# Eight rows of softmax maxima: four small DMAs a unit in place of TensorE products and a VectorE copy

## The edit

The "neg" entries are gone from the schedule, with their products, their ring slots and their VectorE copies. Every unit now ends its maxima with one small reduction into its own column block of mx, and SyncE then issues four DMAs of 128 maxima each, from 128 partitions of mx into 128 places of the one row of QB. The first score product of a unit waits for these four. The sign moves into KP, whose rows from NEG_ROW on are set to -1 instead of 1. SyncE issues the key loads of unit u + 2 behind the row of unit u, and the weight loads go from SyncE to GpSimd. The scheduler knows the row as 2.6 us after the last reduction.

```diff
@@ schedule()
-    maxima = [e for u in range(len(ORDER)) for e in pieces(u) + [("neg", u)]]
+    maxima = [e for u in range(len(ORDER)) for e in pieces(u)]
+    row_load = 2.6
...
-            if e[0] == "max":
-                max_end[e[1]] = t["dve"] + 0.2
-            elif e[0] == "neg":
-                neg_row[e[1]] = t["dve"] + hop
+            if e[0] == "max" and e == pieces(e[1])[-1]:
+                t["dve"] += 0.15
+                neg_row[e[1]] = t["dve"] + row_load
...
@@ tiles
-        mx = sb("mx", [P, 2, HMT, NEG_ROW + 1], f32r)
-        identr = sb("identr", [P, P], f32r)
+        mx = sb("mx", [P, len(ORDER), HMT], f32r)
...
@@ SyncE
+            def load_row(u):
+
+                g, j = ORDER[u]
+                if u == 0:
+                    sp.wait_ge(q_set, 2 * HG)
+                sp.wait_ge(m_ready, u + 1)
+                for t in range(HMT):
+                    blocks = slice(HBLOCKS * j + MB * t, HBLOCKS * j + MB * (t + 1))
+                    sp.dma_start(QB[NEG_ROW:NEG_ROW + 1, g, blocks, :, :].rearrange("o b h i -> o (b h i)").bitcast(f32),
+                                 mx[:, u, t:t + 1].bitcast(f32)).then_inc(row_loaded[u], 16)
+
             spread_first(0)
             spread_first(1)
-            spread_for(1)
             spread_first(2)
             spread_first(3)
-            for u in range(2, len(ORDER)):
-                spread_for(u)
-            for dst, src, done in ((w12[:, :, :].rearrange("p a n -> p (a n)"), w12_in, w12_loaded),
...
-                sp.dma_start(dst, src).then_inc(done, 16)
+            for u in range(len(ORDER)):
+                load_row(u)
+                spread_for(u + 2)
...
@@ TensorE
-                elif kind == "neg":
-
-                    if ORDER[u][1]:
-                        pe.wait_ge(m_ready, sum(j for _, j in ORDER[:u + 1]))
-                    else:
-                        pe.wait_ge(ring_used, RING_INDEX[pieces(u)[-1]] + 1)
-                    for t in range(HMT):
-                        last = nc.tensor.matmul(tile[0:NEG_ROW + 1, t * P:(t + 1) * P], mx[:, u % 2, t, :], identr[:, :],
-                                                start=True, stop=True)
...
                 if kt == 0:
-                    pe.wait_ge(ring_used, RING_INDEX["neg", u] + 1)
+                    pe.wait_ge(row_loaded[u], 16 * HMT)
...
@@ GpSimd
-                nc.gpsimd.memset(KP[NEG_ROW:P, g, :].bitcast(f32), 1.0).then_inc(kp_ones, 1)
+                nc.gpsimd.memset(KP[NEG_ROW:P, g, :].bitcast(f32), -1.0).then_inc(kp_ones, 1)
...
             key_ones(2)
             key_ones(3)
             pool.wait_ge(kp_ones, G - 1)
+
+            for dst, src, done in ((w12[:, :, :].rearrange("p a n -> p (a n)"), w12_in, w12_loaded),
...
+                pool.dma_start(dst, src).then_inc(done, 16)
...
@@ VectorE
-                    dst = mpart[:, u, at, k0 // PIECE:k0 // PIECE + 1] if j else mx[:, u % 2, at, NEG_ROW:]
-                    nc.vector.tensor_reduce(dst, tile[:, 0:keys], AX.X, ALU.max).then_inc(ring_used, 1)
-                    if e == pieces(u)[-1] and j:
+                    parts = mpart[:, u, at, 0:1 + j]
+                    nc.vector.tensor_reduce(parts[:, k0 // PIECE:k0 // PIECE + 1], tile[:, 0:keys], AX.X,
+                                            ALU.max).then_inc(ring_used, 1)
+                    if e == pieces(u)[-1]:
                         dve.wait_ge(ring_used, n + 1)
-                        nc.vector.tensor_reduce(mx[:, u % 2, :, NEG_ROW], mpart[:, u, :, :], AX.X,
+                        nc.vector.tensor_reduce(mx[:, u, :], mpart[:, u, :, 0:1 + j], AX.X,
                                                 ALU.max).then_inc(m_ready, 1)
-                elif kind == "neg":
-                    g, j = ORDER[e[1]]
-                    row = QB[NEG_ROW:NEG_ROW + 1, g, HBLOCKS * j:HBLOCKS * (j + 1), :, :]
-                    nc.vector.tensor_scalar(
-                        row.rearrange("p b h i -> p (b h i)"), tile[NEG_ROW:NEG_ROW + 1, 0:HMT * P], -1.0, None,
-                        ALU.mult).then_inc(ring_used, 1)
```

More of the change, by code:

```diff
@@ L100, in schedule @@
     pe, dve, act = [], [], []
-    maxima = [e for u in range(len(ORDER)) for e in pieces(u) + [("neg", u)]]
+    maxima = [e for u in range(len(ORDER)) for e in pieces(u)]
+    row_load = 2.6
     turns = []
     slots, banks = [0.0, 0.0], [0.0] * SRING
-    exp_end, pv_end, max_end, neg_row = {}, {}, {}, {}
+    exp_end, pv_end, neg_row = {}, {}, {}
     st = pv = mx_at = ring = copied = 0
@@ L130, in schedule @@
             e = maxima[mx_at]
-            ready = slots[ring % 2] if e[0] == "max" else max(slots[ring % 2], max_end[e[1]] + hop)
-            found.append((ready, "max"))
+            found.append((slots[ring % 2], "max"))
         if st < len(STEPS) and st - pv < PRING:
@@ L160, in schedule @@
             e = turns.pop(0)[1] if kind == "turn" else maxima[mx_at]
-            cost, work = 0.22, 0.62 if kind == "max" else 0.4
+            cost, work = 0.22, 0.4
             if kind == "max":
                 mx_at += 1
-                if e[0] == "max":
-                    diagonal = e[3] + e[4] == MKEYS * (e[2] + 1)
-                    cost, work = 0.005 + 0.000417 * e[4] + 0.107 * diagonal, 0.065 + 0.00104 * e[4]
+                diagonal = e[3] + e[4] == MKEYS * (e[2] + 1)
+                cost, work = 0.005 + 0.000417 * e[4] + 0.107 * diagonal, 0.065 + 0.00104 * e[4]
             t["pe"] = start + cost
@@ L312, in block_kernel @@
         w12_loaded, h1_loaded, h2_loaded, w3_loaded = (sem(f"{n}_loaded") for n in ("w12", "h1", "h2", "w3"))
-        nhalf_set, warm_set, ones_set, mx_zero, select_zero, select_set = (
-            sem(n) for n in ("nhalf_set", "warm_set", "ones_set", "mx_zero", "select_zero", "select_set"))
+        nhalf_set, warm_set, ones_set, select_zero, select_set = (
+            sem(n) for n in ("nhalf_set", "warm_set", "ones_set", "select_zero", "select_set"))
+        row_loaded = [sem(f"row_loaded{u}") for u in range(len(ORDER))]
         stats_done, aggr_done, var_done, rstd_done, nmr_done, xn_vector, xn_scalar = (
@@ L685, in _ @@
             for n, quad in ((0, 0), (1, 1), (0, 2)):
-                nc.scalar.activation(select[:, n, :, quad * QUAD:(quad + 1) * QUAD], by_group, ACT.Copy)
-            nc.scalar.activation(identr[:, :], const("ident"), ACT.Copy).then_inc(select_set, 1)
+                last = nc.scalar.activation(select[:, n, :, quad * QUAD:(quad + 1) * QUAD], by_group, ACT.Copy)
+            last.then_inc(select_set, 1)
             x_norm_half(1)
@@ L775, in _ @@
             nc.gpsimd.memset(V[:, :, :, D:VW], 1.0).then_inc(v_ones, 1)
-            nc.gpsimd.memset(mx[:, :, :, :].bitcast(f32), 0.0).then_inc(mx_zero, 1)
             def key_ones(g):
-                nc.gpsimd.memset(KP[NEG_ROW:P, g, :].bitcast(f32), 1.0).then_inc(kp_ones, 1)
+                nc.gpsimd.memset(KP[NEG_ROW:P, g, :].bitcast(f32), -1.0).then_inc(kp_ones, 1)
             pool.wait_ge(v_ones, 1)
-            pool.wait_ge(mx_zero, 1)
             key_ones(1)
@@ L792, in _ @@
             pool.wait_ge(kp_ones, G - 1)
+            for dst, src, done in ((w12[:, :, :].rearrange("p a n -> p (a n)"), w12_in, w12_loaded),
+                                   (h1[:, :, :], h1_in.rearrange("(k p) n -> p k n", p=P), h1_loaded),
+                                   (h2[:, :, :], h2_in.rearrange("(k p) n -> p k n", p=P), h2_loaded),
+                                   (w3[:, :, :], w3_in.rearrange("(k p) n -> p k n", p=P), w3_loaded),
+                                   (wo[:, :], wo_in, tail_loaded),
+                                   (bo[:, :], bo_in, tail_loaded),
+                                   (s3[:, :], s3_in.broadcast_to([P, C]), tail_loaded)):
+                pool.dma_start(dst, src).then_inc(done, 16)
             def split(n):
@@ L883, in k_sum @@
                 nc.vector.tensor_tensor(K1[:, cols], K1[:, cols], K2[:, cols], ALU.add).then_inc(k_summed, 1)
-            nc.vector.memset(KP[NEG_ROW:P, 0, :].bitcast(f32), 1.0).then_inc(kp0_ones, 1)
+            nc.vector.memset(KP[NEG_ROW:P, 0, :].bitcast(f32), -1.0).then_inc(kp0_ones, 1)
             def x_moments(k):
@@ L1002, in entry @@
                                             ALU.subtract).then_inc(ring_used, 1)
-            dve.wait_ge(mx_zero, 1)
             for e in DVE_ORDER:
```

## The program it belongs to

```python
def _softmax(x, axis=-1):
    return jax.nn.softmax(x, axis=axis)
...
        scores = jnp.einsum('bhqd,bhkd->bhqk', q, k) * scale
        causal = jnp.triu(jnp.full((t, t), -jnp.inf, dtype=x.dtype), k=1)
        scores = scores + causal
        attn = jax.nn.softmax(scores, axis=-1)
        out = jnp.einsum('bhqk,bhkd->bhqd', attn, v)
...
        h = jax.nn.silu(_tlin(x, w1_w, w1_s)) * _tlin(x, w2_w, w2_s)
        h = jax.nn.gelu(_tlin(h, h1_w, h1_s), approximate=False)
        h = jax.nn.gelu(_tlin(h, h2_w, h2_s), approximate=False)
        return _tlin(h, w3_w, w3_s)
...
    x = x + _layernorm(_L0_attn_ref(_layernorm(x, axis=-1), ...), axis=-1)
    x = x + _layernorm(_L0_ffn_ref(_layernorm(x, axis=-1), ...), axis=-1)
```

## Where the time went without the edit

| what | value |
|---|---|
| time, median of 3 runs | 144.56 us (144.15 to 147.12) |
| span of the profiled execution, slowest core | 145.2 us |
| its cores | 139.5 to 145.2 us |
| PE busy | 121.2 us, 83% |
| DVE busy | 88.4 us, 61% |
| ACT busy | 71.7 us, 49% |
| POOL busy | 50.0 us, 34% |
| attention, first to last score product of the second kind | 41 to 115 us |

### Its profile

One profiled execution on the slowest core, in us unless ns is written; L12 is line 12 of the kernel. 1 busy time (PEld: TensorE's weight loads), 2 busy tenths in 40 slices (PEclk: granted clock), 3 DMA queues, 4 the chain that ended last, 5 costly groups with the idle time before them and its releaser, 6 DMA issues.

```text
span 145.2 us, 3395 instructions; the slowest of 8 cores (139.5 to 145.2 us)
## 1 busy us (share of the span) xinstructions
PE 121.2 (83%) x1333; PEld 85.6 (59%) x1333; DVE 88.4 (61%) x191; ACT 71.7 (49%) x167; POOL 50.0 (34%) x48
## 2 busy tenths in 40 slices
PE   6518279687888799999999999999999875999950
PEld 2113045356746455676687676777777642999940
DVE  4480495589688876875777677675535335533123
ACT  3223071957842146628627837853746640668210
POOL 8741053204920007999999930000003002000010
PEclk9995955999999968999999999999999999999998
DMA  4889994022499889800000000000000000000001
GB/s 114 153 101 238 229 228 112 0 54 55 96 213 207 190 217 348 274 5 0 5 0 5 0 2 5 0 5 0 7 0 5 0 5 2 0 0 0 0 5 36
DMA packets 7714, 10.58 MB, mean 73 GB/s; under 512 B 849, under 2 KB 4434, under 8 KB 7698
## 3 DMA queue, kind: packets, MB, share of 16 engines
q1 hardware_dynamic: 7698, 10.36, 29.6%
HBM read 7.07 MB, written 0.13 MB: 50 GB/s over the span
## 4 chain that ended last, share of the span: by engine, by line
PE 55%; issue 16%; DVE 12%; DMA 8%; ACT 3%; SPq 3%; POOL 1%; POOLq 1%; DVEq 0%; ACTq 0%
PE PS L565 15%; PE PS L518 13%; PE PS L582 11%; DMA X<-in_x 8%; DVE mpart L965 4%; PE PS L457 4%; PE PS L530 3%; PE PS L521 2%; PE PS L569 2%; ACT XN L668 1%; PE PS L431 1%; DVE mx L965 1%; DVE QB L973 1%; PE PS L535 1%; SPq L347 1%
## 5 line engine op out<-in xcount | busy, mean ns | idle before, releaser
L722 ACT ACTIVATE PR<-PS 128x512 f32<-128x512 f32 (+3 forms) x96 | 40.5, 477 | 33.5 <-PE PS L569 25.6
L965 DVE TENSOR_REDUCE mpart<-PS 128x1 f32<-128x1024 f32 (+3 forms) x32 | 31.5, 1020 | 8.2 <-PE PS L518 7.9
L565 PE MATMUL PS<-QB,KP 128*128 128x512 f32 (+3 forms) x96 | 32.8, 405 | 0.0
L518 PE MATMUL PS<-KP,QB 128*128 128x512 f32 (+1 forms) x80 | 27.0, 418 | 2.1 <-DVE mpart L965 0.8
L819 POOL TENSOR_TENSOR rstd<-var,nhalf 128x1 f32<-128x1 f32 (+1 forms) x5 | 2.9, 587 | 53.9 <-DVE var L924 53.9
L582 PE MATMUL PS<-PR,V 128*9 128x128 f32 (+7 forms) x768 | 20.9, 242 | 0.3 <-ACT PR L722 0.3
L565 PEld LDWEIGHTS PS<-QB,KP 128*128 128x128 f32 x96 | 18.4, 202 | 1.3
L518 PEld LDWEIGHTS PS<-KP,QB 128*128 128x128 f32 x80 | 13.7, 195 | 6.7 <-issue 1.4
L582 PEld LDWEIGHTS PS<-PR,V 128*9 128x9 f32 x768 | 14.7, 90 | 4.2 <-ACT PR L722 2.1
L965 DVE TENSOR_REDUCE mx<-PS 128x1 fp32r<-128x256 f32 (+3 forms) x16 | 13.0, 822 | 4.4 <-PE PS L521 4.2
L569 PE MATMUL PS<-maskb 128*128 128x64 bf16 x64 | 12.8, 203 | 0.0
(11 more groups left out here) (110 smaller groups left out, 178.5 us busy)
## 6 DMA issues: line engine op xcount, KB each, us to landing
h<-in_h SPq DMA_DIRECT2D x2, 1024.0 KB, 9.2
KP<-Khigh SPq DMA_DIRECT2D x12, 128.0 KB, 2.4
X<-in_x SPq DMA_DIRECT2D x4, 256.0 KB, 7.8
cos<-in_cos SPq DMA_DIRECT2D x4, 256.0 KB, 9.5
sin<-in_sin SPq DMA_DIRECT2D x4, 256.0 KB, 9.5
KP<-Klow SPq DMA_DIRECT2D x6, 128.0 KB, 2.4
KP<-Khigh SPq DMA_DIRECT2D x8, 64.0 KB, 2.0
w<-in_w SPq DMA_DIRECT2D x1, 512.0 KB, 5.8
```

The lines of the kernel that those rows point to most:

```text
L518: last = nc.tensor.matmul(tile[:, at:at + width], queries, KP[:, g, k0 + at:k0 + at + width], start=True, stop=not diagonal)
L565: last = nc.tensor.matmul(out, KP[:, g, kt * P:(kt + 1) * P], QB[:, g, b:b + blocks, :, :].rearrange("p b h i -> p (b h i)"), start=True, ...
L722: nc.scalar.activation(PR[:, s % PRING, :, q0:P].rearrange("p h (b i) -> p b h i", i=STEP), PS[:, SBANK + s % SRING, 0:blocks * HG * STEP] ...
L965: nc.vector.tensor_reduce(dst, tile[:, 0:keys], AX.X, ALU.max).then_inc(ring_used, 1)
```

## Expected

TensorE was taken to bound the stretch where the change acts, busy all 15.00 us from 75 to 90 us. -3.7 + 3 = -0.7 us, with a little for additional reductions, gave 144.0 us, range 140.6 to 148.0.

## Timing with the edit

New time over old: 1.089, so slower.

The change made the kernel slower: 156.89 us (median; 155.81 to 157.94) against 145.84 us before, both run on the same chip. The ratio is 1.089, with a 95% interval of 1.083 to 1.095. In some executions the cores of a die show a lower granted clock throughout and the kernel takes some per cent longer, so this ratio, and all times and ratios under Experiments, leave such executions out.

The account below looks back on a forecast made before the run.

Parts of the forecast that it names:

- The removed work, 3.7 us gained: Across the attention units: dropping eight product groups of 0.53 us, 4.2 us of TensorE, takes about 3.7 us off the path.
- The latency, 4.4 us from reduction to row: At each unit's row: four SyncE issues, 2.3 us, plus 2.0 us landing make about 4.4 us, against 1.4 us before.
- Its price, 2 us at the first unit and 1 us at the second: At the first two units: next-unit maxima fill only part of the gap, losing 2 and 1 us; later rows hide.
- the idle TensorE between 48 and 52 us: About the first two units, kernel before: TensorE busy 2.73 of 4 us, said to wait for the second unit's row.
- The rival, rows landing amid the weight loads: First two rows land after 9.2 us, some 7 us more each, half filled: about 149 us; slower by over 2%, chance 0.22.
- The weight loads stay off the path: Weight loads, now issued by GpSimd, cost no time on the path, but share DMA engines with the first rows.

## Afterwards

### Why the prediction was wrong

The prediction was 144.0 us, no change, with a range up to 148.0; measured were 156.89 us, 8.9% more than before.

The main cause is the latency of the row itself in a fixed order of entries. The attention, from the end of the first unit's maxima to the output of the last unit, took 85.4 us instead of 75.6, median over the cores. Leaving out the row DMAs alone gave 9.2 us of it back, and in a kernel without weight loads 7.4 us. Of these 7.4 us, 4.9 came back with the rows in place and as late as ever, when the scheduler that fixes the order was told 4.6 us for a row instead of 2.6 us. The second cause is that 2.75 MB of weights are in flight together with the loads that TensorE waits for: filling the weights without DMAs gave back 4.2 us. With neither row DMAs nor weight loads the attention took 73.8 us, 1.8 us less than before: -1.8 + 7.4 + 4.2 is the 9.8 us of loss.

**The removed work, 3.7 us gained: right in kind, twice too high.** The prediction counted the TensorE time of eight groups of products, 0.53 us each, as nearly all on the path. Units three to eight got 2.0 us shorter (47.6 to 45.6 us), where six groups were worth 3.2 us, and the whole attention without rows and weights 1.8 us. Why half of the removed time doesn't show is not known.

**The latency, 4.4 us from reduction to row: right.** With no weights in flight the first score product came 4.15 us after the reduction.

**Its price, 2 us at the first unit and 1 us at the second: this is the step that failed.** With no weights in flight the first unit was 3.2 us longer with the row than without it, and the second 4.2 us: 7.4 us instead of 3. The prediction assumed that maxima of the next unit would fill much of the gap. But TensorE's order is fixed ahead of the run, and it was made with a row of 2.6 us. TensorE had done its share of maxima and then stood at the score product; the maxima that could have filled the time were placed behind it, so VectorE ran dry too. With rows and no weights, TensorE waited 3.9 us for rows, and VectorE did 5.6 us less work in the 24 us from there on. With 4.6 us in the scheduler in place of 2.6 us, nothing else changed, TensorE waited for no row, the kernel was 5.3 us faster, and the row's price in the attention was 2.4 us, near the 3 us supposed. The row's latency could be read from the trace of before to 0.3 us, the 2.6 us of the diff stood beside it, and the prediction did not ask what an order built on the smaller number does.

The prediction also read the idle TensorE between 48 and 52 us, in the kernel before, as a wait for the second unit's row. The row itself was the least of it, as the times in brackets show: 0.57 us for ScalarE's output copy, 0.43 us for the last reduction and 0.27 us for the row.

```profile
49.21 0.30 PE L535 MATMUL PS<-pack,OT 128*128 128x128 f32 x1 [0.57 <-ACT OT L713]
49.94 0.53 PE L530 MATMUL PS<-identr,mx 128*97 128x128 f32 x4 [0.43 <-DVE mx L968]
...
51.26 0.38 PE L518 MATMUL PS<-KP,QB 128*128 128x256 f32 x1 [0.27 <-DVE QB L973]
```

**The clock: not in the sum.** The kernel before had a mean granted clock of 0.949 on its slowest core, the changed one 0.893. After the wait for the first row TensorE ran at 0.50 to 0.68 for 8 us. How much of the loss this is was not separated; a single fall of the clock in the kernel before came with a second unit of 19.6 us instead of 18.4. The Trainium skill, "TensorE: Matmul & The Clock Gate", Part 1, has the array throttled when it has been idle and released by activity; by that rule a wait costs more than its length, and the traces agree: 4.00 us of busy TensorE from 48 to 52 us held 13 products, at a clock of 0.50.

**The rival, rows landing amid the weight loads: it took part, but as the smaller of two losses.** It was priced at 149 us; by its own terms, 7 us at each of two rows and half of that filled, it comes to 151. The first row took up to 6.5 us to land, less than the 9.2 us supposed, and the weights cost 4.2 us, all of it at the first unit. That this is near the 5 us by which the case exceeded the forecast is luck, as the rival counted two late rows. What it missed is that it comes on top of a larger loss. Issuing the weights from ScalarE instead of GpSimd changed nothing (156.8 us, row landing 6.08 us). The Trainium skill, "DMA: Bandwidth & Descriptors", "Issuing engines are not separate DMA queues", says that DMAs started by different engines run on the same 16 DMA engines and interleave; by that rule no choice of the issuing engine protects a small DMA, and the two issuers of the weights tried here bear it out.

**"The weight loads stay off the path": right only for the kernel before.** There, moving them alone cost nothing (ratio 0.998), because all key loads are issued early, one behind the other. In the changed kernel the key loads of the unit after next wait behind the row of each unit. Without rows, TensorE still waited 2.4 us for such a key load, which took 8.18 us to land, and the weights cost the attention 2.4 us. The prediction overlooked that the keys had become late loads as well.

### What to carry to other kernels

Where engines follow a fixed order, a longer latency must be put into the model that makes the order, with its measured value (here three issues of 0.6 us and 2.1 us from the fourth issue to its landing), or else the work placed behind the wait is held up with it. Ask of each small DMA on the path what bulk transfer is in flight when it is issued, and put bulk loads where nothing that follows is urgent. Before a TensorE and VectorE hop of 1.4 us is given up for a DMA of 4.4 us, see whether its engine time is on the path: here it was worth 1.8 us in the attention, and the DMA cost 9.2 us, or 2.4 us with no bulk load beside it and the right number in the scheduler.

### What the runs showed of the hardware

- A DMA of 128 elements of 4 bytes between partitions landed 2.0 to 2.1 us after its issue with little else in flight (2.8 us for one of the second unit's, with no weight loads in the kernel), and up to 7.0 us after it beside 2.75 MB of weight loads (4.8 to 6.5 us for the first unit's, on the eight cores of the changed kernel); a key load of 128 KB, usually 2.5 us, took 7.3 to 9.4 us beside them.
- SyncE took 0.6 us to issue such a DMA, as much as for one of 64 KB, so the last of four was issued 1.8 us after the first.
- TensorE's granted clock fell to 0.57 in the 4 us behind a stretch in which it had worked 2.73 of 4 us with no wait over 0.8 us (kernel before, slowest core). Between 36 and 68 us it fell on three of the eight cores of that kernel, and on none in the kernel with neither rows nor weight loads.
- The 14 warm-up products behind attention took 5.78 us on the slowest core of the changed kernel and 3.18 us on that of the kernel before. Whether the clock falls there differs from core to core; no run was made to find out on what it depends.
